# DLRM tower: second tile's transposes ahead of layer 2, tables in seven rows a partition, splits that read their unrounded copy from PSUM

**Profile.** The page is one execution under the profiler, slowest core; times in us unless marked ns, Lnnn a source line. Parts: engine busy times, 40 slices in busy tenths (PEclk is TensorE's granted clock), DMA queues, the critical chain, the costliest instruction groups (busy, mean ns, idle before and its releaser), DMA issues.

```text
span 385.6 us, 10690 instructions
## 1 busy us (share of the span) xinstructions
PE 332.4 (86%) x4208; PEld 317.0 (82%) x4208; DVE 236.8 (61%) x173; ACT 152.5 (40%) x254; POOL 257.1 (67%) x269
## 2 busy tenths in 40 slices
PE   0178659499999999999999999999999999998665
PEld 0177558399989998999899998999899989988564
DVE  4299967278736964597449771986369735941110
ACT  1176543234245424534443425442454245344212
POOL 5788887777777777777777776777677767701200
PEclk9999998889999999999999999999999999999969
DMA  2999645546347652567246624666265627501300
GB/s 73 247 276 259 208 101 92 179 100 116 86 77 207 126 108 59 174 154 99 79 145 177 98 89 95 186 125 102 66 201 129 113 60 166 147 22 48 105 2 0
DMA packets 50015, 47.22 MB, mean 122 GB/s; under 512 B 21100, under 2 KB 43908, under 8 KB 49998
## 3 DMA queue, kind: packets, MB, share of 16 engines
q1 hardware_dynamic: 41598, 29.89, 34.3%
q0 software_dynamic: 8384, 17.09, 16.2%
q10 hardware_dynamic: 16, 0.01, 0.0%
HBM read 38.09 MB, written 8.86 MB: 122 GB/s over the span
## 4 chain that ended last, share of the span: by engine, by line
PE 72%; POOL 11%; DMA 5%; issue 5%; ACT 4%; SPq 2%; DVE 1%; POOLq 0%
PE ring L680 35%; PE zps L692 14%; POOL emb L390 11%; PE ring L669 7%; PE ring L698 6%; PE ring L699 5%; PE ring L700 5%; DMA emb<-tbl,idx 3%; ACT xt L537 2%; DMA bounce<-zb 1%; SPq L234 1%; DMA idx<-ids 1%; SPq L242 1%; DMA zs<-bounce 0%; ACT xt L548 0%
## 5 line engine op out<-in xcount | busy, mean ns | idle before, releaser
L390 POOL DMA_INDIRECT emb<-tbl,idx x256 | 252.7, 987 | 84.1 <-issue 75.9
L439 DVE TENSOR_TENSOR onehot<-ids_wide,row_of 128x2048 fp32r<-128x2048 int32 x80 | 179.7, 2281 | 41.4 <-PE ring L680 38.0
L680 PE MATMUL ring<-onehot,table 128*128 128x256 f32 (+1 forms) x1280 | 164.2, 289 | 25.6 <-DVE table L473 19.2
L680 PEld LDWEIGHTS ring<-onehot,table 128*128 128x128 f32 (+1 forms) x1280 | 159.4, 196 | 27.3 <-issue 20.2
L548 ACT COPY xt<-ring 128x256 f32<-128x256 f32 x80 | 55.1, 688 | 86.6 <-PE ring L680 86.4
L692 PEld LDWEIGHTS zps<-xt 128*54 128x54 f32 x2048 | 55.2, 132 | 11.3 <-issue 5.9
L692 PE MATMUL zps<-xt 128*54 128x54 f32 x2048 | 58.6, 217 | 5.3 <-ACT xt L537 3.7
L537 ACT COPY xt<-ring 128x512 f32<-128x512 f32 (+1 forms) x80 | 44.7, 642 | 10.4 <-PE ring L669 10.1
L425 DVE COPY zb<-zps 118x432 f32<-118x432 f32 x32 | 19.3, 603 | 46.6 <-PE zps L692 46.6
L669 PE MATMUL ring<-ident,emb 128*128 128x128 f32 x272 | 36.6, 278 | 10.0 <-DMA emb<-tbl,idx 9.7
L698 PE MATMUL ring<-zs_hi,w_hi 117*128 117x256 f32 (+2 forms) x128 | 38.2, 298 | 5.5 <-DVE zs_lo L467 4.8
(11 more groups left out here) (34 smaller groups left out, 135.8 us busy)
## 6 DMA issues: line engine op xcount, KB each, us to landing
ids_wide<-ids_rows SPq DMA_DIRECT2D x80, 128.0 KB
bounce<-zb SPq DMA_DIRECT2D x32, 182.2 KB
emb<-tbl,idx POOLq DMA_INDIRECT x256
zb<-tbl SPq DMA_DIRECT2D x7, 448.0 KB
bounce<-zb SPq DMA_DIRECT2D x30, 87.8 KB
zs<-bounce SPq DMA_DIRECT2D x84, 27.0 KB
zs<-tbl SPq DMA_DIRECT2D x3, 448.0 KB
emb<-dense SPq DMA_DIRECT2D x16, 64.0 KB
```

Of the source, the lines that this page charges most:

```text
L390: pool.indirect_dma_start(emb[:, k, x, :], None, tables[f], bass.IndirectOffsetOnAxis(ap=idx[:, k, f:f + 1].bitcast(U32), axis=0),).then_i ...
L439: nc.vector.tensor_tensor(onehot[:, t % BUFS, :, :], ids_wide[:, t % SLOTS, :].unsqueeze(1).to_broadcast([P, TC, NS]), row_of[:].unsqueeze ...
L680: last = nc.tensor.matmul(ps[:, 0:NS], table[0:kk, t, h, c, :], onehot[0:kk, t % BUFS, c, :], start=(c == 0 and h == 0), stop=(c == TC - 1 ...
```

**Starting point.**

| | us |
|---|---|
| time, median of 3 runs (387.31 to 388.59) | 387.66 |
| the profiled execution's own time | 387.44 |
| span of its trace | 385.6 |
| TensorE matmul busy in the span | 332.4 (86%) |
| VectorE busy | 236.8 (61%) |
| ScalarE busy | 152.5 (40%) |
| GpSimd busy, nearly all of it gathers | 257.1 (67%) |
| all waits of the transposes for gathers (two, the longest 5.7, ending at 75.25) | 9.7 |
| all waits of the products for the copies of the transposes (7) | 3.7 |

**Computes.**

```python
def reference(r_dense, ids, tbl_0, ..., tbl_25, W_top1, b_top1, W_top2, b_top2, W_top3):
    # r_dense (2048, 128); ids (2048, 26); tables of 1000 to 125000 rows x 128
    e = jnp.stack([tbl_0[ids[:, 0]], ..., tbl_25[ids[:, 25]]], axis=1)
    T = jnp.concatenate([r_dense[:, None, :], e], axis=1)      # (2048, 27, 128)
    Z = jnp.einsum('bnd,bmd->bnm', T, T)
    z = Z[:, iu0, iu1]                                         # 351 pairs above the diagonal
    h = jnp.concatenate([z, r_dense], axis=1)                  # (2048, 479)
    h = jnp.maximum(h @ W_top1 + b_top1, 0.0)                  # 512
    h = jnp.maximum(h @ W_top2 + b_top2, 0.0)                  # 256
    return h @ W_top3                                          # (2048, 1)
```

**Change tried.** There are three parts. First, in the steady passes (1 to 6) the transposes of the second tile stand behind the second half of layer 1 and ahead of the products (0, 2), not behind layer 2; layer 3 stands between the products (1, 1) and (1, 2), and the order of the ring follows. Second, a table is loaded as seven consecutive rows a partition (one stretch of 3,584 bytes) with the rest in an eighth column, and the row numbers are counted to match; the first loads are issued in another order. Third, the unrounded copy that a split subtracts from is copied by ScalarE to PSUM in two halves (the banks of `zps` for the tables and weights, a new tile `zs_raw` for the sums), and VectorE subtracts half by half from there; the split of the last sums stays as it was. Semaphore declarations are left out here.

```diff
...
     TC = STAGE // P
     ROWS = [tables[f].shape[0] for f in TABLED]
+    FULL = min(ROWS) // P
+    assert FULL == max(ROWS) // P == TC - 1
     SLOTS = NT // 2
...
     FILLS = {
         "first": LOOKS[:FIRST_LOOKS] + TURN0 + LOOKS[FIRST_LOOKS:] + TURN1,
-        "steady": OPEN + LOOKS[2:] + LAST[:3] + TURN1 + LAST[3:],
+        "steady": OPEN + LOOKS[2:] + LAST[:2] + TURN1 + LAST[2:],
         "last": OPEN + LOOKS[2:] + TURN1 + LAST,
...
         row_of = psum("row_of", [P, TC])
         zps = [psum(f"zps{e}", [P, UNIT, HALF]) for e in range(2)]
+        zs_raw = psum("zs_raw", [P, C1 // 2, NS])
...
         @block.sync
         def _(sp):
+            def load_idx(i, k):
+                sp.dma_start(idx[:, k, :], ids_t[bass.ds(TILES * i + k, 1), :, :].rearrange("a p f -> p (a f)")
+                             ).then_inc(idx_ready[k], 16)
+
+            def load_dense(i, k):
+                sp.dma_start(emb[:, k, 0, :], dense_t[bass.ds(TILES * i + k, 1), :, :].rearrange("a p d -> p (a d)")
+                             ).then_inc(dense_ready[k], 16)
+
             def load_tile(i, k):
-                t = TILES * i + k
-                sp.dma_start(idx[:, k, :], ids_t[bass.ds(t, 1), :, :].rearrange("a p f -> p (a f)")
-                             ).then_inc(idx_ready[k], 16)
-                sp.dma_start(emb[:, k, 0, :], dense_t[bass.ds(t, 1), :, :].rearrange("a p d -> p (a d)")
-                             ).then_inc(dense_ready[k], 16)
+                load_idx(i, k)
+                load_dense(i, k)
...
                              ).then_inc(ids_wide_loaded[t % SLOTS], 16)
-            load_tile(0, 0)
-            for t in range(BUFS):
-                load_ids_wide(0, t)
-            load_tile(0, 1)
-            for t in range(BUFS, SLOTS):
-                load_ids_wide(0, t)
+            load_idx(0, 0)
+            load_ids_wide(0, 0)
             sp.wait_ge(stage_zero, len(stage))
             for n, (kind, x) in enumerate(PIECES):
                 if piece_before(n) is not None:
-                    sp.wait_ge(piece_lo, piece_before(n) + 1)
+                    sp.wait_ge(piece_raw, 2 * piece_before(n) + 2)
                 loaded, to = stage_loaded[STAGE_OF[n]], stage[STAGE_OF[n]]
                 if kind == "table":
-                    full, rows = ROWS[x] // P, tables[TABLED[x]]
-                    view = to.rearrange("p (c d) -> p c d", d=P)
-                    sp.dma_start(view[:, 0:full, :], rows[0:full * P, :].rearrange("(c p) d -> p c d", p=P)
+                    rows = tables[TABLED[x]]
+                    sp.dma_start(to[:, 0:FULL * P], rows[0:FULL * P, :].rearrange("(p c) d -> p (c d)", c=FULL)
                                  ).then_inc(loaded, 16)
-                    if ROWS[x] > full * P:
-                        sp.dma_start(view[0:ROWS[x] - full * P, full, :], rows[full * P:ROWS[x], :]
+                    if ROWS[x] > FULL * P:
+                        sp.dma_start(to[0:ROWS[x] - FULL * P, FULL * P:], rows[FULL * P:ROWS[x], :]
                                      ).then_inc(loaded, 16)
...
                     sp.dma_start(to.rearrange("p (c o) -> p c o", o=H1), w1[:, x:x + WPC, :]
                                  ).then_inc(loaded, 16)
-                if len(stage) <= n < len(stage) + NT - SLOTS:
+                if n == 0:
+                    for t in range(1, BUFS):
+                        load_ids_wide(0, t)
+                elif n == 1:
+                    load_dense(0, 0)
+                    load_tile(0, 1)
+                elif n == 2:
+                    for t in range(BUFS, SLOTS):
+                        load_ids_wide(0, t)
+                elif len(stage) <= n < len(stage) + NT - SLOTS:
                     load_ids_wide(0, n - len(stage) + SLOTS)
...
         def piece_loaded(n):
             return 16 * sum(piece_dmas(*PIECES[x]) for x in range(n + 1) if STAGE_OF[x] == STAGE_OF[n])
+
+        def half_piece(e):
+            return slice(e * STAGE // 2, (e + 1) * STAGE // 2)
+
+        def raw_half(e):
+            return zps[e][:, :, :].rearrange("p g m -> p (g m)")
...
             nc.gpsimd.memset(ident[:], 0.0).then_inc(consts_zero, 1)
-            nc.gpsimd.iota(row_of_int[:], pattern=[[P, TC]], base=0, channel_multiplier=1).then_inc(consts_made, 1)
+            nc.gpsimd.iota(row_of_int[:, 0:FULL], pattern=[[1, FULL]], base=0, channel_multiplier=FULL
+                           ).then_inc(rows_counted, 1)
+            nc.gpsimd.iota(row_of_int[:, FULL:TC], pattern=[[P, TC - FULL]], base=FULL * P, channel_multiplier=1
+                           ).then_inc(rows_counted, 1)
             pool.wait_ge(consts_zero, 1)
...
                 dve.wait_ge(zs_hi_made, i)
-                nc.vector.tensor_tensor(zs_lo[:], zs[:, :, :], zs_hi[:].bitcast(F32), ALU.subtract
-                                        ).then_inc(zs_lo_made, 1)
+                if i_is(i, PASSES):
+                    nc.vector.tensor_tensor(zs_lo[:], zs[:, :, :], zs_hi[:].bitcast(F32), ALU.subtract
+                                            ).then_inc(zs_lo_made, 1)
+                    return
+                for e in range(2):
+                    dve.wait_ge(zs_raw_made, 2 * (i - 1) + e + 1)
+                    nc.vector.tensor_tensor(zs_lo[:, 2 * e:2 * e + 2, :], zs_raw[:],
+                                            zs_hi[:, 2 * e:2 * e + 2, :].bitcast(F32), ALU.subtract
+                                            ).then_inc(zs_raw_taken, 1)
+                dve.wait_ge(zs_raw_taken, 2 * i + 1)
+                dve.sem_inc(zs_lo_made, 1)
             def piece_to_lo(n):
                 hi, lo = piece_split(*PIECES[n])
                 dve.wait_ge(piece_hi, n + 1)
-                nc.vector.tensor_tensor(lo, stage[STAGE_OF[n]], hi.bitcast(F32), ALU.subtract).then_inc(piece_lo, 1)
+                for e in range(2):
+                    dve.wait_ge(piece_raw, 2 * n + e + 1)
+                    nc.vector.tensor_tensor(lo[:, half_piece(e)], raw_half(e), hi[:, half_piece(e)].bitcast(F32),
+                                            ALU.subtract).then_inc(piece_lo, 1)
...
                         piece_to_lo(n)
-                    dve.wait_ge(piece_lo, len(PIECES))
+                    dve.wait_ge(piece_raw, 2 * len(PIECES))
                     nc.vector.memset(zs[:, 0, :], 1.0).then_inc(bias_step, 1)
...
                     split_zs(PASSES)
-            for e in range(2):
-                nc.vector.memset(zps[e][HALF // 2:HALF, :, :], 0.0).then_inc(zps_zero, 1)
             for piece in stage:
                 nc.vector.memset(piece[:, min(ROWS) // P * P:], 0.0).then_inc(stage_zero, 1)
-            dve.wait_ge(consts_made, 2)
+            dve.wait_ge(rows_counted, 2)
             nc.vector.tensor_copy(row_of[:], row_of_int[:]).then_inc(rows_made, 1)
             dve.wait_ge(rows_made, 1)
-            for t in range(BUFS):
-                make_onehot(0, t)
-                piece_to_lo(t)
+            dve.sem_inc(zs_raw_taken, 1)
+            make_onehot(0, 0)
+            make_onehot(0, 1)
+            piece_to_lo(0)
+            make_onehot(0, 2)
+            piece_to_lo(1)
+            piece_to_lo(2)
             one_pass(0, mlp=False, last=False)
...
                 act.wait_ge(dense_placed, TILES * i)
                 nc.scalar.copy(zs_hi[:], zs[:, :, :]).then_inc(zs_hi_made, 1)
+                if not i_is(i, PASSES):
+                    for e in range(2):
+                        act.wait_ge(zs_raw_taken, 2 * (i - 1) + e + 1)
+                        nc.scalar.copy(zs_raw[:], zs[:, 2 * e:2 * e + 2, :]).then_inc(zs_raw_made, 1)
             def piece_to_hi(n):
                 act.wait_ge(stage_loaded[STAGE_OF[n]], piece_loaded(n))
-                nc.scalar.copy(piece_split(*PIECES[n])[0], stage[STAGE_OF[n]]).then_inc(piece_hi, 1)
+                raw = stage[STAGE_OF[n]]
+                nc.scalar.copy(piece_split(*PIECES[n])[0], raw).then_inc(piece_hi, 1)
+                for e in range(2):
+                    if n > 0:
+                        act.wait_ge(piece_lo, 2 * n + e - 1)
+                    nc.scalar.copy(raw_half(e), raw[:, half_piece(e)]).then_inc(piece_raw, 1)
...
                 if early:
                     take_l1(i, 1)
+                    take_turns(i, 1)
                 take_z(act, nc.scalar.copy, 1, i, 0, 3)
                 if early:
                     take_l2(i)
-                if not i_is(i, 0):
+                if last:
                     take_turns(i, 1)
+                take_z(act, nc.scalar.copy, 1, i, 1, 1)
                 if early:
                     take_l3(i)
-                take_z(act, nc.scalar.copy, 1, i, 1, 1)
                 take_z(act, nc.scalar.copy, 1, i, 1, 3)
...
                 pe.wait_ge(onehot_made, NT * i + t + 1)
                 if i_is(i, 0):
-                    pe.wait_ge(piece_lo, t + 1)
+                    pe.wait_ge(piece_lo, 2 * t + 2)
                 for c in range(TC):
...
```

(24 more changed lines are left out.)

**After the run.** The kernel now needs 1.1% less time.

The changed kernel takes 382.47 us (median of 4 runs), the kernel before 388.12 us in the same set; the ratio is 0.9885, with a 95% interval of 0.984 to 0.9929 (it is worked out over the runs of both kernels, and is not the quotient of the two medians, 0.985). The profiled execution of the changed kernel took 381.92 us and its trace spans 380.1 us, against 385.6 before: 5.5 us less.

The account below looks back on a forecast made before the run. TensorE was taken to bound passes 1 to 7, about 40.9 us each, and the gathers the front. From 387.7 us, minus 11 at the front, plus 2 in the steady passes, came 379 us, range 374.5 to 383.

Parts of the forecast that it names:

- the front: Up to pass 1 going on after its fourth group of gathers: near 64 us instead of 75.25, 11 us earlier.
- The mechanism: Early gathers on GpSimd: subtractions reading one operand from PSUM delay none, against 9.6 us of delay over 54 gathers.
- The last gather of the group that pass 1 waits for: Fourth group of gathers in the first 80 us: its last one starts near 61 us instead of 70.82.
- the landing: From the fourth group's last gather to pass 1 going on: somewhat quicker than 4.3 us.
- The early loads: Table loads in pass 0: they matter only in keeping pass 0 ahead of the gathers, ending near 57 us.
- the net of the steady passes: Gains and losses in the steady passes: about 0.3 us a pass lost, 2 us in all.
- The split of the sums: Just ahead of layer 1 in steady passes: ends near 96.1 us instead of 94.59, making layer 1 0.6 us late.
- The moved transposes: Steady passes: TensorE's waits of 0.20 and 0.41 us, 3.7 us in six passes, against about 0.3 a pass for banks.
- The strongest way to a slower kernel: Split handovers delay layer 1 and ScalarE's queue over 2 us in six passes, gathers stay disturbed: 391 us; slower 0.04.

**Why the forecast had the right sign and too large a gain.**

The forecast was 379 us: 11 us gained at the front (everything up to the third look-up of pass 1), 2 us lost in the steady passes. Measured were 382.47 us.

**The front came out at its number, partly by luck: 11 us expected, 11.2 found** (third look-up of pass 1 at 68.39 instead of 79.62 us). The mechanism was right, and it is the main cause of the gain. While the unrounded copy of a table was read from SBUF, gathers that GpSimd started inside a subtraction took 1.78 us instead of 0.95; with the copy in PSUM all but the first two take about 0.95 (mean 948 instead of 1,127 ns in the first 80 us). The last gather of the group that pass 1 waits for was to start near 61 us, and it started at 61.03 instead of 70.82. With the tables alone put back to SBUF the kernel took 392.33 us, its gathers 1,109 ns, and pass 2 began at 114.87 us, as in the kernel before. The luck is in the rest. The forecast had pass 1 go on near 64 us, because the gathers would land sooner; the landing took 4.43 us as before, and pass 1 went on at 65.46, 9.8 us earlier and not 11. The missing part came from something that the forecast did not have: before the change TensorE, after 5.70 us of idle time, was granted a clock of 0.50 (1.2 GHz) for the next transposes and look-up; after the change it was 1.00 (2.4 GHz) there, and that stretch is 1.4 us shorter.

The Trainium skill's page "SBUF — State Buffer", section "Who interferes with whom", says that a VectorE instruction with two SBUF inputs contends with a GpSimd instruction that reads SBUF; its section "Summary: rules for kernel authors" adds that the second one to issue is blocked until the first finishes. For gathers that start second the traces agree: the gather of 31.84 us ended at 33.62, 0.82 us after the subtraction did. For the other order they do not: subtractions begun at 28.25 and 93.36 us, while a gather that had started before them was running, took their usual 1.22 and 1.23 us.

**The early loads did what the forecast gave them, to keep pass 0 ahead of the gathers, but that is worth a figure of its own.** Pass 0 ended at 60.03 us (57 expected), still ahead of the 65.46. With the old loads alone put back the gathers stayed quick, but the first table was waited for 19.2 instead of 10.8 us, pass 0 ended at 66.22, and the kernel took 387.14 us. The front ends with the later of the two, gathers or pass 0. In the traces the third look-up comes 0.7 us earlier with the early loads alone, 7.7 with the quick gathers alone and 11.2 with both, so the loads pay only once the gathers are quick, and what it costs to undo each part (9.9 and 4.7 us) does not add up to the front's gain.

**The step that failed is the net of the steady passes: a loss of 0.3 us a pass was forecast, 2 us in all; the trace shows 5.7.** Two terms of it were mis-sized.

- The split of the sums (the rounded part and the remainder of layer 1's input) was put at 0.6 us a pass, 3.6 in all. It costs 6.1 us: with the sums alone put back to SBUF the kernel took 376.36 us instead of 382.47. The mechanism was as forecast: two copies and two half subtractions in turn over one PSUM tile, 3.61 us where one rounding and one subtraction took 2.36. The recorded wait of layer 1 is 3.8 us in six passes, also as forecast. But passes 2 to 6 are 0.87 us shorter each without it, 40.89 instead of 41.76, of which the list of waits shows 0.66; and the forecast had left out the last pass. There no layer 1 stands behind the split, yet ScalarE's copies of the last look-ups do, and the products waited 1.74 us for them instead of 0.76.
- The moved transposes were put at 0.6 us a pass gained and 0.3 lost. They gain nothing: 0.84 us were lost between transposes and products before, 0.8 after, and with the moved transposes but the old split of the sums a steady pass takes 40.89 us, as most of them did before the change (40.8 to 40.9). The old wait, for ScalarE's copies of the transposes, is exchanged for the bank that layer 1's second half leaves only after its own split, and for the copies that can begin only then. With the transposes alone put back the kernel took 382.52 us.

Together: the front gives 11.2 us in the traces, the split of the sums takes 6.1 of it in the times, the transposes change nothing. Without that split the gain would have been 11.45 us (387.81 to 376.36).

**The strongest way to a slower kernel did not come.** That was 391 us, from over 2 us lost in each steady pass and gathers that stay disturbed; 0.70 us were lost, and the gathers ran free.

**What to carry to other kernels.**

In this kernel the same rewrite is worth 10 us in one place and costs 6 us in another: a copy that frees a second engine pays where that engine's work ends the wait (pass 0's gathers), and only adds length to the chain where it does not (the sums, whose old split delayed the gathers by 2.6 us in all, none of it on the path). Before a stage in the steady loop is split into halves that hand over one buffer, sum the whole chain up to its consumer, and count what the copying engine has queued behind it, in the last pass too. When two limits lie close together at the front, undo each part alone: one that moves almost nothing by itself, as the early loads here, can still be needed. And compare the forecast with the trace term by term: a term whose number fits can hold two errors.

**What the runs showed of the hardware beyond what I expected.**

Reading one operand from PSUM slows VectorE's subtraction little: two halves of 128 x 512 take 1.28 us in a row (about 1.4 were expected), one of 128 x 1024 with both operands in SBUF 1.22. ScalarE's copies into PSUM take 1.10 us for two halves; in pass 0 VectorE waited for them five times, 6.6 us in all and at most 2.05 at once, and otherwise went on from piece to piece.
